# Perceiver block: a key plane and a query plane for each head in place of shared planes

**Trace summary.** How to read it: one execution, slowest core, us unless ns; L and a number is a source line. 1 busy time by engine, 2 the same in 40 slices (tenths; PEclk the granted TensorE clock), 3 DMA queues, 4 the chain that set the end, 5 groups by cost and what they waited for, 6 DMA issues and landing times.

```text
span 365.9 us, 7702 instructions
## 1 busy us (share of the span) xinstructions
PE 353.8 (97%) x2737; PEld 282.6 (77%) x2737; DVE 237.9 (65%) x439; ACT 252.3 (69%) x1160; POOL 53.0 (14%) x61
## 2 busy tenths in 40 slices
PE   7899999999999999999999999989999999999895
PEld 7688788888888888888877887678888878655554
DVE  3887577765877687677663853563665536839484
ACT  4465488877887888778874887586897967923400
POOL 7002011121111111111111311001111101300000
PEclk9999999999999999999999999999999999999999
DMA  7993703464446446643636663572435342910001
GB/s 279 380 230 84 265 0 87 109 205 101 101 105 199 102 98 204 203 103 93 204 96 181 186 203 86 161 244 73 139 94 131 87 116 59 324 51 2 1 0 57
DMA packets 27926, 49.79 MB, mean 136 GB/s; under 512 B 4712, under 2 KB 8048, under 8 KB 26864
## 3 DMA queue, kind: packets, MB, share of 16 engines
q1 hardware_dynamic: 27872, 49.30, 46.3%
q10 hardware_dynamic: 16, 0.00, 0.0%
HBM read 23.60 MB, written 0.52 MB: 66 GB/s over the span
## 4 chain that ended last, share of the span: by engine, by line
PE 82%; DVE 7%; ACT 4%; issue 2%; SPq 2%; DMA 1%; POOL 0%; POOLq 0%; DVEq 0%; ACTq 0%
PE score L808 12%; PE att L815 8%; PE proj L727 7%; PE proj L739 7%; PE proj L737 7%; PE proj L738 7%; PE proj L728 7%; PE proj L729 7%; PE proj L718 4%; ACT ex L658 2%; PE score L782 2%; PE proj L752 2%; PE score L752 1%; DVE kS L1142 1%; PE proj L965 1%
## 5 line engine op out<-in xcount | busy, mean ns | idle before, releaser
L658 ACT ACTIVATE ex<-score,negmax 128x128 f32<-128x128 f32 x512 | 181.2, 379 | 45.6 <-DVE negmax L1346 44.7
L1346 DVE TENSOR_REDUCE negmax<-score 128x4 f32<-128x512 f32 x128 | 87.4, 686 | 62.1 <-PE score L808 61.8
L658 ACT ACTIVATION_READ_ACCUMULATOR ex<-score,negmax 128x1 f32 x512 | 111.3, 217 | 0.0
L460 POOL TENSOR_TENSOR vn<-v,rsums 128x512 f32<-128x512 f32 x31 | 36.0, 1162 | 234.7 <-DVE rsums L1357 234.7
L737 PE MATMUL proj<-wkv_hi,ctxT_hi 128*128 128x512 f32 (+1 forms) x144 | 53.4, 371 | 0.0
L739 PE MATMUL proj<-wkv_hi,ctxT_lo 128*128 128x512 f32 (+1 forms) x144 | 53.2, 369 | 0.0
L738 PE MATMUL proj<-wkv_lo,ctxT_hi 128*128 128x512 f32 (+1 forms) x144 | 53.1, 369 | 0.0
L727 PE MATMUL proj<-ctxT_hi,wkv_hi 128*128 128x512 f32 x128 | 50.8, 397 | 2.3 <-DVE kS L1142 1.2
L728 PE MATMUL proj<-ctxT_lo,wkv_hi 128*128 128x512 f32 x128 | 50.6, 396 | 0.0
L729 PE MATMUL proj<-ctxT_hi,wkv_lo 128*128 128x512 f32 x128 | 50.6, 395 | 0.0
L1151 DVE TENSOR_TENSOR v<-proj,bias_rows 128x512 f32<-128x512 f32 (+1 forms) x36 | 22.7, 631 | 21.6 <-PE proj L739 21.5
(11 more groups left out here) (248 smaller groups left out, 437.1 us busy)
## 6 DMA issues: line engine op xcount, KB each, us to landing
raw<-in_ctx SPq DMA_DIRECT2D x8, 1024.0 KB, 5.2
kS<-k_hi SPq DMA_DIRECT2D x120, 64.0 KB, 2.0
kS<-k_hi SPq DMA_DIRECT2D x60, 128.0 KB, 2.4
kS<-k_lo SPq DMA_DIRECT2D x58, 128.0 KB, 2.3
ex<-in_L_xattn_Wkv SPq DMA_DIRECT2D x2, 512.0 KB, 6.9
v<-in_L_xattn_Wq SPq DMA_DIRECT2D x1, 1024.0 KB, 9.7
ex<-in_L_xattn_Wkv SPq DMA_DIRECT2D x1, 1024.0 KB, 10.3
fw<-in_L_ffn_weight SPq DMA_DIRECT2D x1, 1024.0 KB, 8.0
```

Source lines behind the costliest of these rows:

```text
L460: nc.gpsimd.tensor_tensor(vn[:, q % 2].rearrange("p t (j d) -> p t j d", j=HG), v[:, u % 2, :, m * P:(m + 1) * P].rearrange("p t (j d) -> ...
L658: ins = nc.scalar.activation(ex[:, q % 2, t, j], score[t][:, j * TQ:(j + 1) * TQ], ACT.Exp, bias=negmax[:, t, j:j + 1], accum_out=sums[:, ...
L1346: nc.vector.tensor_reduce(negmax[:, t], score[t][:].rearrange("p (j q) -> p j q", j=HG), AX.X, ALU.max, negate=True).then_inc(maxed, 1)
```

**Starting point.**

| | before |
|---|---|
| median time of 3 runs | 368.1 us |
| profiled execution: its time, its span | 367.73 us, 365.9 us |
| TensorE busy, matmuls / weight loads | 353.8 us (97%) / 282.6 us (77%) |
| TensorE busy within 60 to 120 us | 60.00 us |
| ScalarE / VectorE / GpSimd busy | 252.3 / 237.9 / 53.0 us |
| granted TensorE clock | 1.00 |
| DMA engines' mean busy share, 60 to 120 us | 0.51 |
| score matmuls (L808) | 384 of 128x256 |

**Reference program.**

```python
x   # (2, 128, 512);  ctx_1024: (2, 2048, 512);  16 heads of 32
# cross attention
q = (layernorm(x) @ Wq + bq)            # heads: (2, 16, 128, 32)
k, v = split(ctx_1024 @ Wkv + bkv)      # heads: (2, 16, 2048, 32)
scores = einsum('bhqd,bhkd->bhqk', q, k) / sqrt(32)
attn = softmax(scores, axis=2)          # over the queries
x = x + einsum('bhqk,bhkd->bhqd', attn, v) @ Wo + bo
# self attention: 4 local heads (causal softmax), 12 heads of blockwise linear attention
x = x + self_attention(layernorm(x)) @ Wo + bo
# FFN: rows and weight quantised to an FP6 grid in blocks of 32
x = x + dequantised(layernorm(x)) @ dequantised(weight).T + bias
```

**Change tried.** Each of the 4 heads of a group has its own plane of keys and of queries. In plane `head`, quadrant (32 rows) `head` holds the key's and the query's high parts; quadrant `head ^ 1` the key's low part and the query's high part; quadrant `head ^ 2` the key's high part and the query's low part; in quadrant `head ^ 3` the queries are zero, and the keys there are another head's. A tile's scores are four matmuls of 128 query columns in place of three of 256. A key piece takes ten copies (4 of 32 rows, 2 broadcasts from 64 rows into two planes each, 4 of 32 low rows) in place of 8, or of 6 in the first unit. In the first unit high and low parts are staged in `wdT` and `fw` (both of the FFN's, free until later), VectorE writes the low part in one instruction, and the load of the FFN's weight into `fw` waits until all four pieces have been copied. `lk_blocks` gets a place for each batch entry in scratch space.

```diff
@@ -33,8 +33,7 @@
 QB = 32
 FP6_MAX = 7.5
 ROUND = 1.5 * 2.0 ** 20
-PLANES = 3
-K_COPIES_FIRST, K_COPIES = 6, 8
+K_COPIES = 10
 Q_COPIES_FIRST, Q_COPIES = 4, 12
 WARM_UP = 10
@@ -157,7 +156,7 @@
 
 
 
-        kS = sb("kS", [P, C, PLANES, UK], F32R)
+        kS = sb("kS", [P, C, HG, UK], F32R)
         k_hi = sb("k_hi", [P, 2, UK], F32R)
         k_lo = sb("k_lo", [P, UK], F32R)
         v = sb("v", [P, 2, UT, E])
@@ -188,12 +187,11 @@
         small = sb("small", [P, 11, 16])
 
 
-        q1S = sb("q1S", [P, C, PLANES, 2 * TQ], F32R)
+
+        q1S = sb("q1S", [P, C, HG, TQ], F32R)
         with ExitStack() as first_batch:
-            q0S = first_batch.enter_context(nc.sbuf_tensor("q0S", [P, C, PLANES, 2 * TQ], F32R))
+            q0S = first_batch.enter_context(nc.sbuf_tensor("q0S", [P, C, HG, TQ], F32R))
         over_planes = sb("over_planes", [P, C, E])
-        lk_blocks = sb("lk_blocks", [P, LH, TQ])
-        spare = sb("spare", [P, E])
         qS = (q0S, q1S)
         with ExitStack() as until_copied:
             q_hi = until_copied.enter_context(nc.sbuf_tensor("q_hi", [P, B, C, TQ], F32R))
@@ -231,6 +229,8 @@
         gv = [a.rearrange("p (g n) -> p g n", g=2 * GG) for a in part(GW, 2 * GG * (HALF + 1))]
         gqT = [a.rearrange("p (m n) -> p m n", m=GG) for a in part(776, GG * HALF)]
         kvm = [a.rearrange("p (m n) -> p m n", m=GG) for a in part(968, GW)]
+
+        lk_blocks = [a.rearrange("p (j q) -> p j q", j=LH) for a in part(968, LH * TQ)]
         attnT = [a.rearrange("p (m q) -> p m q", m=C) for a in part(1352, C * TQ)]
         fine, power2, rounded = part(0, E), part(E, E), part(2 * E, E)
         dots_sb = (xn[:, 1].rearrange("p (j k) -> p j k", j=LH),
@@ -311,15 +311,14 @@
             return slice(0, E // 2) if kind == "V" else slice(E // 2, E)
 
         def k_moved_at(u):
-            return 16 * (K_COPIES_FIRST + K_COPIES * u)
-
-
-        q_hi_places = ((0, 0, 0), (0, 3, 1), (1, 1, 2), (2, 2, 3), (0, 2, 0), (1, 0, 1), (2, 0, 2), (2, 1, 3))
-        q_lo_places = ((0, 1, 0), (1, 2, 1), (1, 3, 2), (2, 3, 3))
-
-        def q_place(b, plane, quadrant, head):
-            cols = slice((head - plane) * TQ, (head - plane + 1) * TQ)
-            return qS[b][D * quadrant:D * quadrant + D, :, plane, cols]
+            return 16 * K_COPIES * (u + 1)
+
+
+        q_hi_places = [(head, head) for head in range(HG)] + [(head ^ 1, head) for head in range(HG)]
+        q_lo_places = [(head ^ 2, head) for head in range(HG)]
+
+        def q_place(b, quadrant, head):
+            return qS[b][D * quadrant:D * quadrant + D, :, head]
 
         def head_rows(head):
             return slice(D * head, D * head + D)
@@ -327,8 +326,8 @@
         def k_stage(m, u):
 
             if u == 0:
-                return (k_hi[:, 0], k_hi[:, 1], k_lo[:], q1_lo[:].rearrange("p c q -> p (c q)"))[m]
-            return k_hi[:, K_NUM["K", m, u] % 2]
+                return wdT[:, m].bitcast(F32R), fw[:, m].bitcast(F32R)
+            return k_hi[:, K_NUM["K", m, u] % 2], k_lo[:]
 
         block = cx.enter_context(nc.Block())
@@ -350,22 +349,23 @@
                 if u:
                     sp.wait_ge(scored, slot_of(u - 1, m, UT - 1) + 1)
                 sp.wait_ge(hi, HI["K", m, u] + 1)
-                stage = k_stage(m, u)
-                for plane, first, rows in ((0, 0, slice(0, D)), (0, D, slice(0, D)),
-                                           (1, 0, slice(D, 3 * D)), (1, 2 * D, slice(D, 3 * D)),
-                                           (2, 2 * D, slice(3 * D, P)), (2, 3 * D, slice(3 * D, P))):
-                    size = rows.stop - rows.start
-                    sp.dma_start(kS[first:first + size, m, plane].bitcast(F32), stage[rows].bitcast(F32)
+                high, low = k_stage(m, u)
+                for head in range(HG):
+                    rows = head_rows(head)
+                    sp.dma_start(kS[rows, m, head].bitcast(F32), high[rows].bitcast(F32)).then_inc(k_moved[m], 16)
+                for pair in range(2):
+                    to, rows = (slice(HALF * n, HALF * (n + 1)) for n in (1 - pair, pair))
+                    sp.dma_start(kS[to, m, 2 * pair:2 * pair + 2].bitcast(F32),
+                                 high[rows].bitcast(F32).unsqueeze(1).to_broadcast([HALF, 2, UK])
                                  ).then_inc(k_moved[m], 16)
-                if u:
-                    sp.wait_ge(drained, NUM["K", m, u] + 1)
-                    for plane, first, rows in ((0, 2 * D, slice(0, 2 * D)), (2, 0, slice(2 * D, P))):
-                        sp.dma_start(kS[first:first + 2 * D, m, plane].bitcast(F32), k_lo[rows].bitcast(F32)
-                                     ).then_inc(k_moved[m], 16)
+                sp.wait_ge(drained, NUM["K", m, u] + 1)
+                for head in range(HG):
+                    sp.dma_start(kS[head_rows(head ^ 1), m, head].bitcast(F32), low[head_rows(head)].bitcast(F32)
+                                 ).then_inc(k_moved[m], 16)
 
             def move_queries(b, places, src):
-                for plane, quadrant, head in places:
-                    sp.dma_start(q_place(b, plane, quadrant, head).bitcast(F32), src[head_rows(head)].bitcast(F32)
+                for quadrant, head in places:
+                    sp.dma_start(q_place(b, quadrant, head).bitcast(F32), src[head_rows(head)].bitcast(F32)
                                  ).then_inc(q_moved[b], 16)
 
             reload_raw(1)
@@ -381,6 +381,8 @@
             move_queries(0, q_hi_places[4:], q_hi[:, 0])
             reload_raw(2)
             sp.wait_ge(cols_ready, 2)
+            for m in range(C):
+                sp.wait_ge(k_moved[m], k_moved_at(0))
             sp.dma_start(fw[:], weight(fW)).then_inc(fw_loaded, 16)
             sp.wait_ge(done["bias_added"], B)
             sp.dma_start(bias_rows[:, 1], abo.partition_broadcast(P)).then_inc(abo_loaded, 16)
@@ -471,9 +473,8 @@
                 pool.wait_ge(abo_loaded, 16)
                 add_bias(1, b)
 
-            def lk_ready():
-                pool.wait_ge(scored, SLOTS * UNITS_PER_B)
-                nc.gpsimd.memset(flat3(lk_blocks[:]), 0.0).then_inc(lk_zero, 1)
+            def lk_ready(b):
+                nc.gpsimd.memset(flat3(lk_blocks[b]), 0.0).then_inc(lk_zero, 1)
 
             def attn_ready(b):
                 nc.gpsimd.memset(gv[b][:, :, HALF:HALF + 1], 1.0).then_inc(done["attn_zero"], 1)
@@ -500,7 +501,8 @@
                 scale(q)
                 slots = range(UT * (q + 1), UT * (q + 2))
                 if ROWS_OUT in slots:
-                    lk_ready()
+                    pool.wait_ge(drained, W_DRAINED)
+                    lk_ready(0)
                 if RESIDUAL in slots:
                     norm_power(0)
                 if NORMALISE in slots:
@@ -514,6 +516,7 @@
                     ffn_bias(0)
             pool.wait_ge(mixed, B + QUARTERS - 1)
             attn_ready(1)
+            lk_ready(1)
             norm_power(1)
             ffn_power(1)
@@ -536,11 +539,11 @@
 
             def split_K(m, u):
                 n = K_NUM["K", m, u]
-                if n >= C:
-                    _, m2, u2 = K_ORDER[n - C if n < C + 2 else n - 2]
+                if n >= C + 2:
+                    _, m2, u2 = K_ORDER[n - 2]
                     act.wait_ge(k_moved[m2], k_moved_at(u2))
                 act.wait_ge(piece, NUM["K", m, u] + 1)
-                nc.scalar.activation(k_stage(m, u), bank_of["K", m, u][:], ACT.Identity, bias=bk_col[:, m:m + 1]
+                nc.scalar.activation(k_stage(m, u)[0], bank_of["K", m, u][:], ACT.Identity, bias=bk_col[:, m:m + 1]
                                      ).then_inc(hi, 1)
 
             split_T(0, 0)
@@ -570,8 +573,8 @@
             act.wait_ge(q_out, C)
             nc.scalar.activation(q_hi[:, 0], qs[:, 0], ACT.Copy).then_inc(q_hi_out, 1)
             act.wait_ge(zeroed, 1)
-            for plane, quadrant, head in q_hi_places[:4]:
-                nc.scalar.activation(q_place(0, plane, quadrant, head), qs[head_rows(head), 0], ACT.Copy
+            for quadrant, head in q_hi_places[:4]:
+                nc.scalar.activation(q_place(0, quadrant, head), qs[head_rows(head), 0], ACT.Copy
                                      ).then_inc(q_placed, 1)
             nc.scalar.activation(q_hi[:, 1], qs[:, 1], ACT.Copy).then_inc(q_hi_out, 1)
@@ -583,11 +586,11 @@
 
             def lqk_out(b):
                 act.wait_ge(done["lqk_done"], b + 1)
-                act.wait_ge(lk_zero, 1)
+                act.wait_ge(lk_zero, b + 1)
                 nc.scalar.activation(lq[:, b], lqk_bank[b][:, 0:P], ACT.Copy, scale=QSCALE)
                 for j in range(LH):
                     rows = slice(D * j, D * j + D)
-                    ins = nc.scalar.activation(lk_blocks[rows, j], lqk_bank[b][rows, P:2 * P], ACT.Copy)
+                    ins = nc.scalar.activation(lk_blocks[b][rows, j], lqk_bank[b][rows, P:2 * P], ACT.Copy)
                 ins.then_inc(done["lqk_out"], 1)
 
```

(27 more changed lines are left out.)

**Forecast.** The prediction took TensorE to bound the slots: 368.1 us before, plus 13 us for four score matmuls a tile paced by weight loads, plus 7 us for later first scores, gives 388 us, range 378 to 397.

**Outcome.** The edit cost 6.0% of the run time.

The changed kernel takes 390.7 us, the median of 4 runs (389.03 to 391.29), against 368.0 us before: a ratio of 1.060, interval 1.0582 to 1.0619, 22.7 us slower. The profiled execution has a span of 388.5 us, 22.6 us more than before.

A forecast was written before the change was run, and what follows sets the result against it.

The forecast's parts named there:

- The load sets the pace: Score matmuls in the slots: a 128-column weight load, not the streamed columns, sets the pace, about 105 ns each.
- Its other side: Score matmuls: loads overlap so well that each takes half of 0.117 us, 15 us saved, 360 us; chance of faster 0.10.
- What a tile costs: Four score matmuls at 0.11 to 0.117 us: 0.09 to 0.12 us more a tile, about 13 us over 128 tiles.
- How long the queue holds the first scores: SyncE's queue at the start: sixteen more copies take 10 us, 3.1 us of slack swallows part, first scores 7 us later.
- What stands behind an idle TensorE: Start: TensorE idles until the first scores, about 7 us later; no further cost was counted.
- VectorE's merged instructions are hidden: Start: the half-height drains merged into one are hidden behind the later first scores, with no term in the sum.
- Later pieces cost nothing: Key pieces after the first unit: eight slots for their copies, so no cost.

**Why the prediction was right.**

The forecast was 388 us in a range of 378 to 397, from two causes: score matmuls bound by their weight loads (13 us), and first scores held up by a longer copy queue (7 us). Both are the causes. The measured loss is 22.7 us, and it has two main parts of about equal size: the first scores wait for a longer queue of copies (9.2 us, and 2.8 us more in clock behind the wait), and four score matmuls a tile (128 keys, 4 heads), each held to 0.11 us by its weight load, cost more than three of twice the columns (9 to 11 us).

| | forecast | measured |
|---|---|---|
| first scores start later | 7 us | 9.2 us |
| TensorE at half clock after the wait | not in the sum | 2.8 us |
| slots, at full clock | 13 us | 10.6 us, about 1.1 us of it a wait |
| sum | 20 us | 22.6 us (span) |

**The load sets the pace: right.** The changed kernel streams a third fewer score columns, but matmuls of 128 columns start 0.11 us apart where those of 256 started 0.117 us apart. With only 64 keys loaded and the same 128 columns streamed, the matmul takes 0.06 us, and the load's own duration falls from 193 to 136 ns. So what costs is the loading of 128 stationary columns, four times a tile in place of three, and a plane for each head buys nothing unless the load gets shorter. The forecast read this from two load durations (188 ns for 128 columns, 109 ns for 32), which gave 105 ns. Its other side, a matmul at half of 0.117 us and 360 us in all, is met only where the load is short or hidden: 0.06 us with 64 keys, and 0.06 us for the first matmul of a tile. The Trainium skill, TensorE: Matmul & The Clock Gate, section LDWEIGHTS (loading the stationary operand), puts a load at its number of columns divided by 1.2 in nanoseconds, 107 ns for 128 and 53 ns for 64; the 0.11 us between starts agrees with the first, and 0.06 us leaves room for the second without showing it, since 128 streamed columns take as long with the load hidden. Its section Back-to-back issue gap has about 81 ns for a stream of loads and matmuls with 128 columns; with this kernel's float32r operands the measured pace is 0.11 us, and that decides.

**What a tile costs: too high.** The step took 0.11 to 0.117 us for each of the four matmuls and came to 0.09 to 0.12 us more a tile. The first load of a tile hides behind a projection matmul of 512 columns (0.23 us), and that score matmul takes 0.06 us and not 0.11, so four take 0.40 us, or 0.42 us where two tiles follow each other. The projection matmul behind them takes 0.28 us for 0.23, probably since its own load has only a short matmul to hide behind; no run separates that. That is 0.085 us a tile in the period of four slots, 10.9 us over 128 tiles by that count. Measured with the start repaired (the queries' copies ahead of the last two key pieces, 376.5 us) the slots cost 10.6 us more than before, 1.1 us of that for another reason. With matmuls put into the wait, where that wait is absent, they cost 9.2 us: 5.4 us in the first 64 tiles, as the count has it, and 3.8 us in the last 64. Why those cost less stays open.

**How long the queue holds the first scores: too low.** The step counted 0.63 us an issue on SyncE's queue and 10 us for sixteen more copies of the keys, less 3.1 us of slack, the time that the queue stood idle ahead of the query copies in the old kernel. The forty issues took 28.1 us, 0.70 us each: the sixteen of the keys' low parts took 11.9 us, 0.74 us each, five of them 0.8 to 1.0 us, and one copy of a high part took 1.1 us. The 24 before had taken 15.75 us, not 15.1. That is 12.35 us more, less 3.1 us: 9.2 us.

**What stands behind an idle TensorE: left out.** The forecast said that TensorE would idle but gave the idle time no further cost. It stood still for 11.55 us and came back at a granted clock of 0.50; matmuls of 512 columns started 0.43 us apart for about 5 us. With matmuls of no use put into the wait, the clock stayed at 1.00 and the kernel took 386.75 us, 3.95 us less; 2.8 us of that are gained by the second tile. With sixteen useless copies added to the old kernel, 2.5 us are lost at the same place, behind an idle time of 7.63 us. The Trainium skill, TensorE: Matmul & The Clock Gate, section Part 1: The HAM clock gate (the "warmup" mystery), has an idle array fall to 1.2 GHz and rise to 2.4 GHz under work; the traces here agree, 0.50 behind the wait and 1.00 later.

**VectorE's merged instructions are hidden: right.** TensorE was done with its work ahead of the scores 1.9 us earlier than before, and only waited longer. Where the query copies came first, the gain showed: the scores started 1.7 us earlier than in the old kernel.

**Later pieces cost nothing: nearly right.** The forecast put the ten copies of each later key piece at no cost. Only one wait of 1.1 us near the end reached TensorE; it was there with the start repaired (1.3 us) and absent with matmuls in the wait. But VectorE's waits for the copies rose from 0.5 to 4.6 us, and with score matmuls at 0.06 us they rose to 15.1 us: that kernel became 15 us faster where its own period of four slots lets 22 us be expected. How much of those 7 us is the copies, and how much the other waits of that kernel, wasn't separated.

The two causes add up, roughly. The start alone, as sixteen more copies in the old kernel, costs 9.75 us; the start repaired in the new one leaves 8.5 us, which holds 10.6 us of slots less 1.7 us because its first scores start even earlier than in the old kernel. Of the 4.4 us that this sum lacks, those 1.7 us are one part, and 1.9 us are another: the sixteen added copies held up the first scores by 7.3 us, the slower issues of the changed kernel by 9.2 us. The errors of the sum (2.2 and 2.8 us too little, 2.4 us too much) partly cancelled, and the total is closer than its terms.

**What to carry to other kernels.**

Fewer streamed columns save nothing when a matmul is already as short as its weight load: count the loads (here 0.11 us for 128 stationary columns) before splitting a matmul into narrower ones. Copies added in front of a transfer that releases the first work are paid in full once the queue's slack is used up (3.1 us here), one issue after another, and again in the clock if TensorE stands still meanwhile; putting the urgent copies ahead of those needed later took 14 us off this kernel, and matmuls in the wait took off 4.

**What was not expected of the hardware.**

An issue on SyncE's queue isn't one price: copies of the same 64 KB took from 0.5 to 1.1 us each there, with no wait shown, where the sum had taken 0.63 us for all. What makes the slower ones slow stays open. And behind the idle time TensorE ran for about 6 us at half speed, though only 2.8 us were lost, since the low clock ended with the first slot: its twelve matmuls of 512 columns lost 0.19 us each, 2.3 us, and the score matmuls on either side the rest.
